# Two-layer graph network and two-sided convolution on one core: the branch on tiny entries moved from between pass 1 and pass 2 to the end of the program

## What was changed

The test's arithmetic moves into pass 2 (its VectorE part after the slots n = 7 and n = 10, its matmul after n = 8). The load of the flag and the branch move behind pass 3; the general path, if taken, clears the semaphores and repeats all three passes from the masked matrix. In pass 1 the stages of the panels before run one or two slots later, the LayerNorm scaling of a panel is done in slot 0 of the panel after next, and the sums of panel 7 are taken in pass 2, after its first slot.

```diff
 def pe_pass1, panel:
-                    if late and q == 0:
+                    if late and q == 1:
                         stage_hT(p - 2)
-                    if late and q == 1:
+                    if late and q == 2:
                         stage_layer2(p - 2)
-                    if post and q == (3 if second_panel else 2):
+                    if post and q == 3:
                         stage_own(p - 1, 1 - par)
-                    if post and q == (4 if second_panel else 3):
+                    if post and q == 5:
                         stage_layer1(p - 1)
             panel_loop2(pe, None, 0, panel)
-            stage_sums(PANELS - 1)
...
 def act_pass1, panel:
                     if late and q == 0:
+                        normalise(p - 2)
+                    if late and q == 1:
                         relus(p - 2)
-                    if post and q == (3 if second_panel else 2):
+                    if post and q == 4:
                         copies(p - 1, 1 - par)
-                    if post and q == 7:
-                        normalise(p - 1)
...
 def dve_pass1, panel:
-                    if late and q == 2:
+                    if late and q == 3:
                         layer2(p - 2, par)
-                    if post and q == (5 if second_panel else 4):
+                    if post and q == 6:
                         layer1(p - 1, 1 - par)
...
 def act_pass2:
             act.wait_ge(S1.slot_pe, PANELS * SLOTS)
-            act.wait_ge(S1.sums_out, PANELS)
...
                 if n == 0:
+                    normalise1(PANELS - 2)
+                if n == 1:
                     relus1(PANELS - 2)
-                if n == 2:
+                if n == 3:
                     copies1(PANELS - 1, 1)
-                if n == 8:
+                if n == 9:
                     normalise1(PANELS - 1)
-                if n == 9:
+                if n == 10:
                     relus1(PANELS - 1)
...
+        def dve_bad(dve):
+            dve.wait_ge(S1.slot_act, PANELS * SLOTS)
+            dve.scalar_tensor_tensor(sg[:, :], nz[:, :], 2.0, sg[:, :], ALU.mult, ALU.add, accum_out=fl[:, 0:1])
+            dve.reduce_max(fl[:, 1:2], cs_all[:, :], AX.X)
+            dve.drain()
+            dve.tensor_scalar(fl[:, 0:1], fl[:, 0:1], float(PANELS * SLOTS * SLOTW), None, ALU.not_equal)
+            dve.tensor_scalar(fl[:, 1:2], fl[:, 1:2], CS_LIMIT, None, ALU.is_gt)
+            dve.drain()
+            dve.tensor_tensor(fl[:, 3:4], fl[:, 0:1], fl[:, 1:2], ALU.max).then_inc(bad_ready, 1)
+
+        def dve_flag(dve):
+            dve.wait_ge(bad_summed, 1)
+            dve.tensor_scalar(flag_i[:, :], ps[:, SMALL, 8:9], 1.0, None, ALU.min).then_inc(flag_ready, 1)
...
 def dve_pass2:
-            edge1(PANELS - 1, 1)
+            dve.wait_ge(S1.folded, PANELS)
             for n, (p, q) in enumerate(ORDER2):
...
+                if n == 0:
+                    dve.wait_ge(S1.sums_out, PANELS)
+                    if detect:
+                        dve_save_sums(dve, steps1, PANELS - 1)
+                    edge1(PANELS - 1, 1)
-                if n == 2:
+                if n == 3:
                     layer2(PANELS - 2, 0)
-                if n == 4:
+                if n == 5:
                     layer1(PANELS - 1, 1)
-                if n == SPLIT + 5:
+                if n == 7 and detect:
+                    dve_bad(dve)
+                if n == 10 and detect:
+                    dve_flag(dve)
+                if n == SPLIT + 6:
                     layer2(PANELS - 1, 1)
...
 def pe_pass2, split_half:
+                if n == 0:
+                    stage_sums(PANELS - 1)
                 pe.wait_ge(lo2, n + 1)
...
-                if n == 0:
+                if n == 1:
                     stage_hT(PANELS - 2)
-                if n == 1:
+                if n == 2:
                     stage_layer2(PANELS - 2)
-                if n == 2:
+                if n == 3:
                     stage_own(PANELS - 1, 1)
-                if n == 3:
+                if n == 4:
                     stage_layer1(PANELS - 1)
+                if n == 8 and detect:
+                    pe.wait_ge(bad_ready, 1)
+                    pe.matmul(ps[:, SMALL, 8:9], ones[:, :], fl[:, 3:4], start=True, stop=True).then_inc(bad_summed, 1)
-                if n == 9:
+                if n == 10:
                     stage_hT(PANELS - 1)
-                if n == 10:
+                if n == 11:
                     stage_layer2(PANELS - 1)
...
 def act_pass3, end:
             r = PANELS - 1
+            flag = load_flag(act) if detect else None
             copies(r, 1)
...
         @block.sync
         def _(sp):
-            sp_pass1(sp, S1, adj, True)
-            sp.wait_ge(flag_ready, 1)
-            flag = sp.value_load(flag_i[0:1, 0:1], min_val=0, max_val=1)
-            with sp.If(flag > 0):
+            sp_passes(sp, adj)
+            with sp.If(load_flag(sp) > 0):
                 sp_general(sp)
-                sp_pass2(sp, masked_dram)
-            with sp.Else():
-                sp_pass2(sp, adj)
-            sp_pass3(sp)
...
         @block.scalar
         def _(act):
-            act_small_rows(act)
-            act.wait_ge(const_ready, 3)
-            act_pass1(act, S1, True)
-            general(act, act_general)
-            act_pass2(act)
-            act_pass3(act)
+            flag = act_passes(act, True)
+            with act.If(flag > 0):
+                act_general(act)
+            act.wait_ge(stored, 16 * PANELS + 16)
```

More of the change, by code:

```diff
@@ L259, in T2 @@
             return ps[:, T[i], :]
[L262 to L266, removed]
         const_ready = sem("const_ready")
-        setup_t = sem("setup_t")
-        setup_c = sem("setup_c")
-        setup_m = sem("setup_m")
-        setup_done = sem("setup_done")
         bad_ready = sem("bad_ready")
@@ L274, in gnn_program @@
         flag_ready = sem("flag_ready")
-        loaded = [sem(f"loaded{q}") for q in range(SLOTS)]
-        xp_in = [sem(f"xp_in{k}") for k in range(2)]
-        rows_in = [sem(f"rows_in{k}") for k in range(ROW_SLOTS)]
-        x2_in = [sem(f"x2_in{k}") for k in range(QUARTERS)]
-        x1_in = [sem(f"x1_in{k}") for k in range(2)]
-        S1 = Pass1Signals(sem, "a", loaded, xp_in)
-        SG = Pass1Signals(sem, "g", [sem(f"loaded_g{q}") for q in range(SLOTS)], [sem(f"xp_in_g{k}") for k in range(2)])
         gen_enter = sem("gen_enter")
-        gen_leave = sem("gen_leave")
         gen_cs_t = sem("gen_cs_t")
@@ L291, in gnn_program @@
         gen_step = sem("gen_step")
+        gen_cleared = sem("gen_cleared")
+        weights_in = sem("weights_in")
+        self_w_in = sem("self_w_in")
+        rows_vec_in = first_sem = sem("rows_vec_in")
+        x_in = [sem(f"x_in{q}") for q in range(SLOTS)]
+        block_in = [sem(f"block_in{b}") for b in range(BLK - 1)]
+        setup_t = sem("setup_t")
+        setup_c = sem("setup_c")
+        setup_m = sem("setup_m")
+        setup_done = sem("setup_done")
+        loaded = [sem(f"loaded{q}") for q in range(SLOTS)]
+        xp_in = [sem(f"xp_in{k}") for k in range(2)]
+        rows_in = [sem(f"rows_in{k}") for k in range(ROW_SLOTS)]
+        x2_in = [sem(f"x2_in{k}") for k in range(QUARTERS)]
+        x1_in = [sem(f"x1_in{k}") for k in range(2)]
+        S1 = Pass1Signals(sem, "a", loaded, xp_in)
         hi2 = sem("hi2")
@@ L384, in panel @@
                         sp.wait_ge(S.slot_dve, p * SLOTS + (q + 1 - SLOTS))
-                    if load_x and isinstance(p, int) and p == 0 and q == 0:
+                    if isinstance(p, int) and p == 0 and q == 0:
                         first_blocks(sp, src)
@@ L461, in sp_pass3, with pe_setup @@
             panel_loop(sp, None, 0, panel)
[L464 removed]
+        def pe_setup(pe, run):
             pe.wait_ge(const_ready, 8)
             pe.wait_ge(rows_vec_in, 16 * 15)
[L467 removed]
+            pe.wait_ge(weights_in, 16 * 7 * run)
             pe.transpose(ps[:, YT, 0:13], st_vec, ident[0:13, 0:13])
@@ L536, in dve_setup, with dve_setup_products @@
             dve.sem_inc(setup_c, 2)
-        def dve_setup_products(dve):
-            dve.wait_ge(self_w_in, 16 * 2)
+        def dve_setup_products(dve, run):
+            dve.wait_ge(self_w_in, 16 * 2 * run)
             dve.wait_ge(setup_m, 1)
@@ L609, in panel @@
                 for q in range(SLOTS):
-                    by_block = wait_x and not post and q == 0
+                    by_block = not post and q == 0
                     if not by_block:
                         pe.wait_ge(S.loaded[q], (p + 1) * 16)
-                    if wait_x and not post:
+                    if not post:
                         pe.wait_ge(x_in[q], 16)
@@ L625, in panel @@
                         stage_sums(p - 1)
-                    if wait_x and second_panel and q == 0:
-                        pe_setup(pe)
-                    if wait_x and second_panel and q == 2:
```

(133 more changed lines are left out.)

27 lines of the change are left out of this document (9 added, 18 removed).

## The computation

```python
def _layer(h, M, W_in, b_in, W_out, b_out, W_self, b_self, gamma, beta):
    A = M / (jnp.sum(M, axis=0, keepdims=True) + EPS)
    mask = A > THRESH                                   # THRESH = 1e-06
    W = jnp.where(mask, A, 0.0)
    T = h @ W_in + b_in
    weighted_sum = jnp.einsum('ji,jd->id', W, T)
    weight_sum = jnp.sum(W, axis=0)
    has_edge = jnp.any(mask, axis=0)
    agg = jnp.where(has_edge[:, None], weighted_sum / (weight_sum[:, None] + EPS), T)
    out = agg @ W_out + b_out + (h @ W_self + b_self)
    return layernorm(out) * gamma + beta

h = relu(_layer(x, adj, ...))      # 128 -> 256
h = relu(_layer(h, adj, ...))      # 256 -> 128
x1 = layernorm(x + h)
# each side: ax = a @ x;  h = ax + (1 + eps) * ax;  three times h = relu(h @ W[i].T + b[i])
out = layernorm(x1 + concat(side(x1, adj), side(x2, adj)) @ Wm.T + bm)
```

## Where the time went without the edit

| | |
|---|---|
| median of 3 runs | 1006.78 us (1006.23 to 1007.07) |
| profiled execution, its own time | 1007.42 us |
| span of the profiled execution | 1005.3 us |
| mean granted TensorE clock | 0.973 |
| PE busy | 937.2 us, 93% |
| DVE busy | 746.4 us, 74% |
| ACT busy | 570.4 us, 57% |
| POOL busy | 291.2 us, 29% |
| HBM read, written | 206.91 MB, 4.19 MB |

### One profiled run, no edit

How to read it: one execution, slowest core, us unless ns; L and a number is a source line. 1 busy time by engine, 2 the same in 40 slices (tenths; PEclk the granted TensorE clock), 3 DMA queues, 4 the chain that set the end, 5 groups by cost and what they waited for, 6 DMA issues and landing times.

```text
span 1005.3 us, 11532 instructions
## 1 busy us (share of the span) xinstructions
PE 937.2 (93%) x3521; PEld 638.2 (63%) x3521; DVE 746.4 (74%) x974; ACT 570.4 (57%) x630; POOL 291.2 (29%) x353
## 2 busy tenths in 40 slices
PE   7899999999995889899999689999999999999995
PEld 2355565565563665566666367787878787878783
DVE  3598988989987563577777579777777787777760
ACT  6687898797793452466666353434343434344442
POOL 1125325325324130456666660110111011101011
PEclk9999999999997898999999889999999999999998
DMA  9995767767710484899998999999797979797800
GB/s 315 364 365 184 258 211 235 231 222 229 231 52 3 132 288 144 289 318 361 353 365 270 220 208 210 209 222 202 156 193 155 192 155 191 156 197 151 163 1 21
DMA packets 233062, 211.62 MB, mean 211 GB/s; under 512 B 7384, under 2 KB 171244, under 8 KB 233020
## 3 DMA queue, kind: packets, MB, share of 16 engines
q1 hardware_dynamic: 224048, 205.55, 77.3%
q10 hardware_dynamic: 8492, 4.21, 1.6%
q0 software_dynamic: 480, 1.38, 0.4%
HBM read 206.91 MB, written 4.19 MB: 210 GB/s over the span
## 4 chain that ended last, share of the span: by engine, by line
PE 66%; DVE 12%; POOL 9%; issue 5%; ACT 4%; DMA 2%; SPq 2%; DVEq 0%; ACTq 0%; POOLq 0%
PE ps L620 15%; PE ps L1256 11%; PE ps L1250 11%; PE ps L1251 11%; PE ps L1280 4%; DVE ml L1151 3%; PE ps L597 3%; PE ps L1203 3%; DMA ring<-in_adj_dram 2%; DVE acc L856 2%; POOL ln L711 1%; DVE bnst L753 1%; PE ps L1287 1%; PE ps L1194 1%; POOL ln L709 1%
## 5 line engine op out<-in xcount | busy, mean ns | idle before, releaser
L620 PE MATMUL ps<-ring,xs 128*128 128x512 f32 x512 | 230.0, 602 | 11.7 <-DMA ring<-in_adj_dram 11.7
L1347 ACT ACTIVATE mh<-ring 128x2048 fp32r<-128x2048 f32 x64 | 122.5, 1914 | 200.4 <-PE ps L1256 195.5
L1432 DVE TENSOR_TENSOR ml<-ring,mh 128x2048 fp32r<-128x2048 f32 x64 | 148.3, 2318 | 85.5 <-ACT mh L1347 85.5
L620 PEld LDWEIGHTS ps<-ring,xs 128*128 128x128 f32 x512 | 97.0, 193 | 125.4 <-issue 110.9
L1151 DVE TENSOR_TENSOR ml<-ring,mh 128x1024 fp32r<-128x1024 f32 x96 | 121.3, 1310 | 54.9 <-ACT mh L1027 53.9
L1425 DVE STREAM_TRANSPOSE ring<-ring 128x2048 f32<-128x2048 f32 x64 | 147.6, 2307 | 14.7 <-DMA ring<-in_adj_dram 7.5
L708 POOL TENSOR_TENSOR ln<-mv,lnc 128x4 f32<-128x4 f32 x32 | 30.1, 940 | 362.9 <-DVE mv L757 362.9
L680 ACT ACTIVATE junk_a<-ring,nbig 128x2048 int8<-128x2048 f32 x64 | 128.0, 2000 | 9.0 <-DMA ring<-in_adj_dram 4.6
L1027 ACT ACTIVATE mh<-ring 128x1024 fp32r<-128x1024 f32 x96 | 98.4, 1055 | 34.9 <-PE ps L1194 27.4
L1250 PE MATMUL ps<-mh,x1h 128*128 128x512 f32 x256 | 111.4, 435 | 6.3 <-DVE x1l L1330 6.3
L856 DVE TENSOR_TENSOR acc<-acc,ring 128x2048 f32<-128x2048 f32 x48 | 113.4, 2362 | 3.3 <-DMA ring<-in_adj_dram 2.3
(11 more groups left out here) (169 smaller groups left out, 1369.5 us busy)
## 6 DMA issues: line engine op xcount, KB each, us to landing
ring<-in_adj_dram SPq DMA_DIRECT2D x119, 1024.0 KB, 6.4
ring<-in_adj_dram SPq DMA_DIRECT2D x260, 256.0 KB, 5.3
xp<-in_x_dram SPq DMA_DIRECT2D x16, 256.0 KB, 6.9
xs<-in_x_dram SPq DMA_DIRECT2D x8, 256.0 KB, 9.1
x_rows<-z ACTq DMA_DIRECT2D x8, 256.0 KB, 6.3
self<-in_L_gnn_x_dram SPq DMA_DIRECT2D x16, 128.0 KB, 4.1
ring<-x_rows SPq DMA_DIRECT2D x8, 256.0 KB, 6.3
xp<-x_rows SPq DMA_DIRECT2D x8, 256.0 KB, 6.1
```

Of the source, the lines that this page charges most:

```text
L620: last = pe.matmul(ps[:, par, :], xs[:, k, :], ring[:, q, b * PANEL:(b + 1) * PANEL], start=(k == 0), stop=False, skip_group_check=True)
L1347: act.activation(pieces(mh, q), turned_slot(q), ACT.Copy).then_inc(hi3, 1)
L1432: dve.tensor_tensor(pieces(ml, q), turned_slot(q), pieces(mh, q).bitcast(FP32), ALU.subtract).then_inc(lo3, 1)
```

## Forecast, written ahead of the run

Where the change acts, a serial hand-over between pass 1 and pass 2, not TensorE, was taken to set the pace. 1006.8 - 10.4 (hand-over) - 1.5 (clock) + 1.2 (test) + 0.4 (end) = 996.5, stated as 996 us; range 990 to 1001.

## Measured

Faster: a run takes 0.58% less time than it did.

| | before | after |
|---|---|---|
| median of 8 runs | 1006.92 us | 1002.02 us |
| ratio, 95% interval | | 0.9942 (0.993 to 0.9955) |
| profiled execution, its own time | 1007.42 us | 1001.9 us |
| span | 1005.3 us | 1000.1 us |
| mean granted TensorE clock | 0.973 | 0.979 |

The medians differ by 4.9 us, 0.5%; the ratio of the runs says 0.6%, with 0.45 to 0.7% as its interval. The forecast was 996, with a range of 990 to 1001. One outlying execution took 3358.73 us; its cause was not looked into, and it enters the median (1001.97 without it) and no ratio. Without it the runs of the changed kernel lie between 998.69 and 1004.61 us, and they differ more from each other than those of before (1006.23 to 1008.66).

The account below looks back on a forecast made before the run.

Parts of the forecast that it names:

- the gate between pass 1 and pass 2: Between the passes: sums, test, flag, read and branch run serially, TensorE restarts only at 322.76 us; the change removes this.
- What the hand-over cost: Start of pass 2: first low part done at 315.8 us and not 326.2, a gain of 10.4 us.
- The 4.6 us in which the profile shows nothing: Between passes 1 and 2, after flag, read and branch: 4.6 us before TensorE restarts at 322.76, part of the gate.
- ScalarE's start at 311 us: End of pass 1: ScalarE can begin the high parts of pass 2 at about 311 us.
- the later stages change nothing in pass 1: Pass 1: TensorE is already busy throughout, so moving stages to later slots changes nothing there.
- One to two microseconds from the clock: Start of pass 2: a shorter idle stretch may give back 1 to 2 us of the low TensorE clock.
- that wait: Early pass 2: ScalarE's next high parts wait for panel 6's LayerNorm factors (near 315 to 318 us), at no net time.
- the 1.5 us in the sum for the clock: Start of pass 2: the gain from the less lowered clock, entered in the sum as minus 1.5 us.
- The 1.2 us for the test in pass 2: Inside pass 2: DVE (VectorE) does the test there, adding about 1.2 us.
- The step that failed: From pass 2 to the end: the 10.4 us hand-over gain entered the sum whole, with no loss at pass 3's start.
- The sum: Whole kernel: 1006.8 - 10.4 - 1.5 + 1.2 (test) + 0.4 (end) = 996.5 us, stated as 996.
- The end: End of the program: the branch on ScalarE behind the last store may add 0 to 1 us, 0.4 in the sum.

## Afterwards

### Why the prediction had the direction right and missed its range

**The main cause of the 4.9 us is the gate between pass 1 and pass 2.** With the gate alone removed, all stages in their old slots, the kernel took 1001.83 us (ratio 0.9945), as much as with the whole change (1002.02, ratio 0.9942), to within the intervals of about 2 us to either side.

**What the hand-over cost: right.** It was forecast that the first low part of pass 2 would be done at 315.8 us and not at 326.2, 10.4 us earlier. It was done at 315.9, and the last product on a whole slot in pass 2 started 10.1 us earlier (553.3 against 563.4).

**The 4.6 us in which the profile shows nothing: right to count them as a cost of the gate.** With every engine still waiting for the flag but neither reading it nor branching, the kernel took 1003.8 us instead of 1007.34. From the flag to TensorE's restart it took 1.4 us instead of 4.4, and to the first low part 2.8 instead of 6.6: 3.8 us for the read and the branch. The page "Runtime: NRT & Kernel Launch" of the Trainium skill (section "Instruction fetch mechanics") says that a taken branch to instructions that were not fetched ahead first waits for a DMA to bring them. The traces agree as far as they reach: four instruction packets move in the five microseconds from 318 us on in the kernel before, one in the five microseconds behind the flag without the branches.

**ScalarE's start at 311 us, and that the later stages change nothing in pass 1: wrong, at no cost in the profile.** With its stages in later slots TensorE ended pass 1 at 313.5 us and not at 311.1, and ScalarE's high part began at 313.5; with the gate removed and the stages left in their old slots TensorE ended at 311.2. VectorE's additions of pass 1 took 2.57 us on average with the later slots and 2.36 with the old ones, but its fold ended at 314.6 as before (314.5), and it is VectorE that set the first low part.

**One to two microseconds from the clock: not seen.** Between 325 and 340 us the granted clock rose from 0.71 to 0.95, but the way from the first low part to the first whole slot took 63.4 us (378.1 - 314.7) after 63.0 (388.0 - 325.0). With the old slots it took 61.2 (380.7 - 319.5). What the clock gave, the packed stages took: TensorE waited 2.8 us for ScalarE's next high part, which stood behind the LayerNorm scaling of panel 6 (318.37 to 320.35 us). The forecast had called that wait free. So the 1.5 us in the sum for the clock did not come. The 1.2 us for the test in pass 2 can't be told apart either: its operations keep VectorE 0.9 us (358.09 to 358.95) and 0.15 us for the flag, and no run separates what they cost there.

**The step that failed is that what is gained at the hand-over arrives at the end.** The sum knew only terms at the hand-over and 0.4 us at the end, and put the start of pass 3 at nothing without a reason. In the profiled execution of the changed kernel 3.5 of the 10.1 us were lost between the last whole slot of pass 2 and the seventh high part of pass 3: 1.9 before the first high part, 0.6 up to the third, which stood behind a load of `x2`, and 1.1 behind it. In this last part lies a low part of VectorE that took 4.34 us and not 2.29, because GpSimd's subtraction on 128x1024 elements had begun 0.19 us before it; with that subtraction left out, it took 2.29. In a second profile of the same kernel VectorE began 0.09 us before GpSimd and kept its 2.29 us, the next low part took 4.42, and only 0.6 us were lost. The page "SBUF — State Buffer" of the Trainium skill (section "SBUF: two separate sides") calls the port pair that VectorE and GpSimd share "an exclusive lock, not a bandwidth split"; between a VectorE operation with two inputs in SBUF and a GpSimd operation that reads SBUF, whichever starts first has it for the whole instruction. Both traces agree, with 4.34 us behind GpSimd and 2.29 ahead of it. In a third execution the subtraction's record begins 0.05 us ahead of a low part's, and yet the subtraction took longer (4.53 us) and the low part 2.26: one of the two is held up, and at that distance the start times don't say which.

**How much of the loss is typical, and what delays the start of pass 3, stays open.** From the last whole slot of pass 2 to the last high part of pass 3 the kernel before took 412.7 us, the changed kernel 416.2 and 413.3 in two profiles, and 415.4 without reads and branches at the end. With only the gate removed it took 413.4, and with the wait kept but neither read nor branch 413.6. The kernel before with the two subtractions left out took 413.4, 0.7 more than with them, so the one profile that everything is compared with had a short pass 3, and a typical loss may be well under 3.5 us. Without the two subtractions the changed kernel took 412.9, but 1.4 of the 3.2 us by which it beat the first profile at the last high part were there at pass 3's first high part, and 1.8 at the third, before any subtraction that was left out. Its median is 1000.95 us, against 1001.05 and 1002.02 in the two sets of runs with them: too near to tell apart. So the slow low part is shown, and that it costs the median anything is not. The single runs of the changed kernel (998.69 to 1004.61) go with the mean granted clock, 0.982 in the fastest and 0.973 in the slowest. One trace suggests how: with the clock at 0.54 and not 0.95 between 325 and 340 us, the way from the first low part to the first whole slot took 67.8 us instead of 63.4. Why the clock falls in one execution and not in another was not tried.

**The end: mis-sized.** The branch behind the last store was put at 0 to 1 us, 0.4 in the sum. It costs 1.4: from the issue of that store the span goes on for 3.6 to 3.7 us in all four profiles with the branch at the end, and for 2.3 in the kernel before and 2.35 with the reads and branches left out. The branch stands behind the store on the same engine, and two or three instruction packets move between the issue of the store and the end of the span; without the branch none does. This term is the one part of the miss that every profile shows. Without branches and without the general path the median was 999.1 us, inside the forecast's range.

With the measured distances the sum for the profiled execution is 10.1 - 3.5 - 1.4 = 5.2 us, the difference of the spans (1005.3 - 1000.1).

### What to carry to other kernels

A gate that all engines wait on costs what the markers behind it show: here 5.5 us at the first low part for a path that is never taken, 3.8 of them the read and the branch and 1.7 the test, and 7.2 us at the end of pass 2. Count such a cost from the event that opens the gate: by start times alone the read and the branch would have seemed to cost 1.3 us more, by which the two executions differed before the flag. Before taking such a gain for one at the end, follow one marker through each later phase: a phase where engines meet at a fixed order of events (here the start of pass 3, with its loads and with VectorE and GpSimd on the same 10 us) can give part of it back. Two profiles differ there by microseconds with the same code, so a loss read from one pair of profiles needs a second one. A branch behind the last store isn't hidden by the store.

### What the runs showed of the hardware that had not been expected

- A low part of 128x2048 elements on VectorE takes 2.29 us alone, and 4.1 to 4.4 us when a subtraction of GpSimd on 128x1024 (2.35 us alone) has begun just before it: 4.11 in the kernel before, 0.41 us behind the subtraction's start, 4.34 in the changed one, 0.19 us behind. Where the subtractions were nearly over it took 2.64. It was not delayed when it began first, by 0.09 us. At such distances the start times don't tell the order safely: in the changed kernel without the last two subtractions one subtraction begins at 557.79 and a low part at 557.84, and it is the subtraction that took longer (4.53 us), while the low part took 2.26.
- A branch whose path isn't taken cost 2.84 us of empty time on VectorE in the middle of the program, behind a read of the flag of 0.97 us, and 1.4 us at the end of the program, with four and three instruction packets in these stretches. It isn't the same on every engine: ScalarE started its first high part 1.2 us after the flag (319.54 after 318.37).
- The granted clock of the same code in the same phase was 0.95 in one execution and 0.54 in another, and with it the way from the first low part to the first whole slot was 63.4 us and 67.8; in two more executions it was 63.5, at 0.91 and 0.95.
